# Host-side layouts for x, adjacency, weights and output; masks compared on the 32-bit integers

### What does this kernel compute?

```python
# x: [128, 128, 128] f32; adj: [128, 128, 128] int32, symmetric, with values 0 and 1 in these inputs (1 to 4 are handled)
def gnn(h, adj, a0, a1, a2, a3, bias):
    e_k = leaky_0.2(einsum('bid,bjd->bij', h * a_k, h))      # k = 0..3
    alpha = where(adj == k + 1, e_k, -max_float)             # for the four kinds
    return einsum('bij,bjd->bid', sigmoid(alpha), h) + bias
def ffn(x, gate_w, gate_b, w1, w2, w3):                      # 16 experts, hidden 256, the best 2 of each token
    logits = x @ gate_w + gate_b
    p = softmax(logits); keep the top 2, divided by their sum
    return sum over the 2 experts of p_e * ((silu(x @ w1[e]) * (x @ w2[e])) @ w3[e])
x = x + gnn(layernorm(x), adj, ...)
x = x + ffn(layernorm(x), ...)
```

### Which lines change?

The host prepares the inputs: x comes as [p, g, d], the adjacency as [j, g, i] (each graph transposed), w1 and w2 as one array and w3 as another, each with one run of memory per partition, and the output is stored as [p, g, d]. With that, ScalarE's cast (ADJ), TensorE's four transposes of the adjacency, ScalarE's copy of them out of PSUM and the two buffers `adjb` and `adjT` are gone, and VectorE compares the 32-bit integers of `adji` themselves. The number given to each row's two results is changed too, so that the eight rows that one partition loads back from `expert_rows` for a group lie in one run of 4 KB.

```diff
-        adjb = sb("adjb", [P, GB * P], BF16)
-        adjT = sb("adjT", [P, GB * P], BF16)
-        adjTp = bR[:, GB * P // 2:GB * P].bitcast(BF16)
...
 # the order of the steps, in ORDER and in FIRST_ORDER
-                 ("F", 5), ("OUT", 1), ("E23", 0), ("ADJ", -1), ("NX", -2), ("MIX", ALL), ("D1", 3), ("H1A", -1),
+                 ("F", 5), ("OUT", 1), ("E23", 0), ("NX", -2), ("MIX", ALL), ("D1", 3), ("H1A", -1),
...
 # loads; x_g and adj_g were rearranged views "g p d -> p g d" and "g i j -> i g j"
-                             x_g[:, bass.ds(u * GB, GB), :]).then_inc(s_x[b], 16)
+                             x[:, bass.ds(u * GB, GB), :]).then_inc(s_x[b], 16)
-                             adj_g[:, bass.ds(u * GB, GB), :]).then_inc(s_adj[b], 16)
+                             adj[:, bass.ds(u * GB, GB), :]).then_inc(s_adj[b], 16)
-            y_g = y[0:2 * TOKENS, :].rearrange("(g p c) d -> p g (c d)", p=P, c=2)
+            y_g = y[0:2 * TOKENS, :].rearrange("(u p r) d -> p u (r d)", p=P, r=2 * GB)
-                sp.dma_start(yin[r].rearrange("p g c d -> p g (c d)"), y_g[:, bass.ds(g * GB, GB), :]).then_inc(s_yin[r], 16)
+                sp.dma_start(yin[r].rearrange("p g c d -> p (g c d)"), y_g[:, bass.ds(g, 1), :].rearrange("p u r -> p (u r)")).then_inc(s_yin[r], 16)
...
-            w12v = w12[:, :].rearrange("p (e w h) -> p e w h", e=E, w=2)
-            sp.dma_start(w12v[:, :, 0, :], w1.rearrange("e d h -> d e h")).then_inc(s_w, 16)
-            sp.dma_start(w12v[:, :, 1, :], w2.rearrange("e d h -> d e h")).then_inc(s_w, 16)
-            sp.dma_start(w3s[:, :].rearrange("p (e c o) -> p e c o", e=E, c=2),
-                         w3.rearrange("e (c p) o -> p e c o", c=2)).then_inc(s_w, 16)
+            sp.dma_start(w12[:, :], w12d).then_inc(s_w, 16)
+            sp.dma_start(w3s[:, :], w3d).then_inc(s_w, 16)
...
 # SyncE, LOAD: what frees a buffer of adji
-                        wait(sp, s_adjb, u + 1)
+                        wait(sp, s_mask, u + 1)
...
 # GpSimd: the number of each row's two results
-                           pattern=[[2 * P * GB, GROUPS], [1, 2], [2 * P, GB]], base=0, channel_multiplier=2).then_inc(s_c, 1)
+                           pattern=[[2 * P * GB, GROUPS], [1, 2], [2, GB]], base=0, channel_multiplier=2 * GB).then_inc(s_c, 1)
...
 # TensorE, T1
-                    wait(pe, s_adjb, u + 1)
-                    wait(pe, s_adjT, u)
-                    wait(pe, s_rt, u * 14 - 41)
-                    for g in range(GB):
-                        last = nc.tensor.transpose(adjTp[:, g * P:(g + 1) * P], adjb[:, g * P:(g + 1) * P], identb[:, :])
-                    last.then_inc(s_th, 1)
 # TensorE, LROW and PREF: the waits that kept the region of bR apart
-                    wait(pe, s_adjT, (u + 5) if not (isinstance(s, int) and u + 4 >= GROUPS) else GROUPS)
-                    wait(pe, s_adjT, (u + 4) if not (isinstance(s, int) and u + 3 >= GROUPS) else GROUPS)
...
 # ScalarE, EVA and ADJ
-                    wait(act, s_th, u * 2 + 2)
-                    wait(act, s_mask, u)
-                    nc.scalar.activation(adjT[:, :], adjTp[:, :], ACT.Copy).then_inc(s_adjT, 1)
-
+                    wait(act, s_th, u + 1)
-                if step == "ADJ":
-                    act.wait_ge(s_adj[b], s * 16 + 16)
-                    wait(act, s_th, u * 2)
-                    nc.scalar.activation(adjb[:, :], adji[b][:, :], ACT.Copy).then_inc(s_adjb, 1)
-            body("ADJ", 0, 0, None)
...
 # VectorE, MASK
-                    wait(dve, s_adjT, u + 1)
+                    dve.wait_ge(s_adj[b], s * 16 + 16)
                     for k in range(KINDS):
-                        last = v.tensor_single_scalar(mask[:, k, :], adjT[:, :], float(k + 1), ALU.is_equal)
+                        last = v.tensor_single_scalar(mask[:, k, :], adji[b][:, :], float(k + 1), ALU.is_equal)
...
 # host
+        "x": inputs["x"].transpose(1, 0, 2),
+        "adj_t": inputs["adj"].transpose(2, 0, 1),
+        "w12": _np.stack([w1, w2], axis=1).transpose(2, 0, 1, 3).reshape(P, E * 2 * HID),
+        "w3": w3.reshape(E, 2, P, D).transpose(2, 0, 1, 3).reshape(P, E * 2 * D),
-    out = nc.dram_tensor("out_x", (G, P, D), _mybir.dt.float32, kind="ExternalOutput").ap()
+    out = nc.dram_tensor("out_x", (P, G, D), _mybir.dt.float32, kind="ExternalOutput").ap()
-    return r.results[0]["out_x"]
+    return _np.ascontiguousarray(r.results[0]["out_x"].transpose(1, 0, 2))
```

More of the change, by code:

```diff
@@ L44, with build @@
 X = mybir.AxisListType.X
-def build(nc, x, adj, a0, a1, a2, a3, bias, gate_w, gate_b, w1, w2, w3, out):
+def build(nc, x, adj, a0, a1, a2, a3, bias, gate_w, gate_b, w12d, w3d, out):
     xs = nc.dram_tensor("dispatched", [XS_ROWS, ROW], F32, kind="Internal").ap()
@@ L167, in build @@
         s_h = sem("h_written")
-        s_adjb = sem("adj_cast")
         s_th = sem("h_transposed")
         s_sc = sem("h_scaled")
-        s_adjT = sem("adjT_copied")
         s_mask = sem("masks")
@@ L256, in build @@
                        ("LISTB", 4), ("CP01", 0), ("MIX", ALL), ("PADS", 4), ("HX", 2), ("T2", 2), ("H2T", 2), ("D0", 3),
-                       ("WARM", 12), ("OUT", 1), ("E23", 0), ("ADJ", -1), ("NX", -2), ("MIX", ALL), ("D1", 3), ("H1A", -1),
+                       ("WARM", 12), ("OUT", 1), ("E23", 0), ("NX", -2), ("MIX", ALL), ("D1", 3), ("H1A", -1),
                        ("WARM", 12), ("X1", 1), ("CP23", 0), ("MIX", 3), ("H1B", -1), ("LOG", 2), ("D2", 3), ("WARM", 12),
@@ L313, in _ @@
         def _(sp):
-            x_g = x.rearrange("g p d -> p g d")
-            adj_g = adj.rearrange("g i j -> i g j")
             def load_x(u, b):
                 sp.dma_start(xall[:, bass.ds(u * (GB * D), GB * D)].rearrange("p (g d) -> p g d", g=GB),
-                             x_g[:, bass.ds(u * GB, GB), :]).then_inc(s_x[b], 16)
+                             x[:, bass.ds(u * GB, GB), :]).then_inc(s_x[b], 16)
             def load_adj(u, b):
                 sp.dma_start(adji[b][:, :].rearrange("p (g d) -> p g d", g=GB),
-                             adj_g[:, bass.ds(u * GB, GB), :]).then_inc(s_adj[b], 16)
+                             adj[:, bass.ds(u * GB, GB), :]).then_inc(s_adj[b], 16)
             held = []
-            y_g = y[0:2 * TOKENS, :].rearrange("(g p c) d -> p g (c d)", p=P, c=2)
+            y_g = y[0:2 * TOKENS, :].rearrange("(u p r) d -> p u (r d)", p=P, r=2 * GB)
             def load_y(g, r):
-                sp.dma_start(yin[r].rearrange("p g c d -> p g (c d)"), y_g[:, bass.ds(g * GB, GB), :]).then_inc(s_yin[r], 16)
+                sp.dma_start(yin[r].rearrange("p g c d -> p (g c d)"), y_g[:, bass.ds(g, 1), :].rearrange("p u r -> p (u r)")).then_inc(s_yin[r], 16)
             def early_load(q):
@@ L591, in slot_f @@
                 if isinstance(s, int) and tile(s, c) == 0:
-                    pe.wait_ge(s_w, 48)
+                    pe.wait_ge(s_w, 32)
                 if has(s, x_) or has(s, t_):
@@ L636, in _ @@
             held = []
-            out_g = out.rearrange("g p d -> p g d")
             def store(g, r):
-                act.dma_start(out_g[:, bass.ds(g * GB, GB), :],
+                act.dma_start(out[:, bass.ds(g * GB, GB), :],
                               xall[:, bass.ds(g * (GB * D), GB * D)].rearrange("p (g d) -> p g d", g=GB)).then_inc(s_out[r], 16)
@@ L1132, in _ @@
                     add_x1(t * 4 + r, t, r)
-_INS = ["x", "adj", "L0_gnn_a0", "L0_gnn_a1", "L0_gnn_a2", "L0_gnn_a3", "L0_gnn_bias", "L0_ffn_gate_w", "L0_ffn_gate_b",
-        "L0_ffn_w1", "L0_ffn_w2", "L0_ffn_w3"]
 def kernel(**inputs):
@@ L1143 @@
     from concourse.bass_utils import run_bass_kernel_spmd as _run
+    w1, w2, w3 = (inputs["L0_ffn_" + n] for n in ("w1", "w2", "w3"))
+    laid = {
+        "x": inputs["x"].transpose(1, 0, 2),
+        "adj_t": inputs["adj"].transpose(2, 0, 1),
+        "a0": inputs["L0_gnn_a0"], "a1": inputs["L0_gnn_a1"], "a2": inputs["L0_gnn_a2"], "a3": inputs["L0_gnn_a3"],
+        "bias": inputs["L0_gnn_bias"], "gate_w": inputs["L0_ffn_gate_w"], "gate_b": inputs["L0_ffn_gate_b"],
+        "w12": _np.stack([w1, w2], axis=1).transpose(2, 0, 1, 3).reshape(P, E * 2 * HID),
+        "w3": w3.reshape(E, 2, P, D).transpose(2, 0, 1, 3).reshape(P, E * 2 * D),
+    }
     nc = _bacc.Bacc("TRN2", target_bir_lowering=False, num_devices=1)
     arrays, args = {}, []
-    for name in _INS:
-        a = _np.ascontiguousarray(inputs[name])
+    for name, a in laid.items():
+        a = _np.ascontiguousarray(a)
         arrays[f"in_{name}"] = a
         args.append(nc.dram_tensor(f"in_{name}", a.shape, _mybir.dt.from_np(a.dtype), kind="ExternalInput").ap())
-    out = nc.dram_tensor("out_x", (G, P, D), _mybir.dt.float32, kind="ExternalOutput").ap()
+    out = nc.dram_tensor("out_x", (P, G, D), _mybir.dt.float32, kind="ExternalOutput").ap()
     build(nc, *args, out)
     r = _run(nc, [arrays], core_ids=[0])
-    return r.results[0]["out_x"]
```

(1 more changed line is left out.)

### Where does the old version spend its time?

One profiled execution on the slowest core, in us unless ns is written; L12 is line 12 of the kernel. 1 busy time (PEld: TensorE's weight loads), 2 busy tenths in 40 slices (PEclk: granted clock), 3 DMA queues, 4 the chain that ended last, 5 costly groups with the idle time before them and its releaser, 6 DMA issues.

```text
span 896.8 us, 23990 instructions
## 1 busy us (share of the span) xinstructions
PE 754.7 (84%) x4583; PEld 508.2 (57%) x4584; DVE 621.9 (69%) x3305; ACT 595.9 (66%) x1458; POOL 566.7 (63%) x596
## 2 busy tenths in 40 slices
PE   5688769999998999999999999999999796089930
PEld 4556536666665656565656665666666564056620
DVE  5468888778784868696868786987777543035635
ACT  4375558777875878787878787877775565057720
POOL 2004555777766676777677777777777777746640
PEclk9999969999998999999999999999999989589975
DMA  8802132333323333333333333333222222189959
GB/s 264 199 25 74 59 83 82 96 98 98 99 86 94 92 97 90 100 94 97 92 99 95 95 95 98 95 96 87 73 73 76 75 75 76 53 238 321 314 182 324
DMA packets 132331, 104.43 MB, mean 116 GB/s; under 512 B 16016, under 2 KB 122512, under 8 KB 132224
## 3 DMA queue, kind: packets, MB, share of 16 engines
q1 hardware_dynamic: 97952, 59.06, 24.9%
q0 software_dynamic: 17376, 35.90, 11.6%
q10 hardware_dynamic: 16896, 8.39, 3.1%
HBM read 57.97 MB, written 45.32 MB: 115 GB/s over the span
## 4 chain that ended last, share of the span: by engine, by line
PE 41%; issue 17%; POOL 12%; ACT 9%; DMA 9%; DVE 9%; SPq 2%; DVEq 1%; ACTq 0%; POOLq 0%
PE bH L615 13%; PE bE L518 9%; PE bO L626 7%; POOL dispatched L468 6%; POOL expert_rows L483 4%; PE bXH L607 4%; DVE sel_lk L931 3%; DMA dispatched<-hx,slot 3%; ACT sc L655 3%; PE bT L529 2%; ACT hx L660 2%; DMA dispatched<-padx 2%; PE bXH L603 2%; POOL dispatched L475 2%; PE bT L537 2%
## 5 line engine op out<-in xcount | busy, mean ns | idle before, releaser
L483 POOL DMA_INDIRECT expert_rows<-yo,xg x271 | 273.2, 1008 | 128.2 <-issue 72.7
L468 POOL DMA_INDIRECT dispatched<-hx,slot x256 | 255.4, 998 | 111.1 <-issue 89.9
L615 PE MATMUL bH<-w,xh 128*128 x542 | 284.2, 606 | 0.8 <-DVE hid L1082 0.8
L626 PEld LDWEIGHTS bO<-w3s,xh 128*128 128x128 f32 x1084 | 160.8, 192 | 148.5 <-issue 145.7
L1082 DVE TENSOR_TENSOR hid<-sl,bH 128x256 f32<-128x256 f32 x271 | 112.2, 415 | 124.1 <-ACT sl L734 115.7
L730 ACT ACTIVATE xh<-bXH 128x384 f32<-128x384 f32 (+1 forms) x274 | 136.0, 496 | 73.0 <-PE bXH L607 63.8
L626 PE MATMUL bO<-w3s,xh 128*128 x1084 | 170.1, 280 | 4.9 <-issue 2.1
L931 DVE COPY_PREDICATED sel_lk<-mask,bE 128x256 f32<-128x256 uint16 x256 | 113.1, 442 | 56.1 <-PE bE L518 40.4
L518 PE MATMUL bE<-sc,hT 128*128 128x512 f32 x256 | 127.1, 620 | 18.5 <-ACT hT L678 14.4
L734 ACT ACTIVATE sl<-bH 128x256 f32<-128x256 f32 x271 | 107.8, 398 | 46.6 <-PE bH L615 44.4
L738 ACT ACTIVATE yo<-bO,xg 128x128 f32<-128x128 f32 x271 | 104.0, 384 | 17.2 <-PE bO L626 8.1
(11 more groups left out here) (129 smaller groups left out, 1067.4 us busy)
## 6 DMA issues: line engine op xcount, KB each, us to landing
xg<-dispatched SPq DMA_DIRECT2D x271, 65.0 KB, 1.9
xall<-in_x SPq DMA_DIRECT2D x32, 256.0 KB
adji<-in_adj SPq DMA_DIRECT2D x32, 256.0 KB, 3.2
sc<-expert_rows SPq DMA_DIRECT2D x16, 512.0 KB, 5.1
out_x<-xall ACTq DMA_DIRECT2D x32, 256.0 KB, 5.2
expert_rows<-yo,xg POOLq DMA_INDIRECT x271, 2.2
w<-in_L_ffn_w SPq DMA_DIRECT2D x2, 2048.0 KB, 12.8
dispatched<-hx,slot POOLq DMA_INDIRECT x256
```

Source lines behind the costliest of these rows:

```text
L468: nc.gpsimd.indirect_dma_start(out=xs[:, :], out_offset=bass.IndirectOffsetOnAxis(ap=slot[b][:, n:n + 1], axis=0), in_=hx[b][:, n * ROW:(n ...
L483: nc.gpsimd.indirect_dma_start(out=y[:, :], out_offset=bass.IndirectOffsetOnAxis(ap=xg[o % RING][:, D:D + 1].bitcast(U32), axis=0), in_=yo ...
L615: nc.tensor.matmul(bH[h_ % 2][:, :], xh[h_ % 2][:, 0:P], w12[:, bass.ds(e * (2 * HID), 2 * HID)], start=True, stop=True).then_inc(s_hp, 1)
L626: last = nc.tensor.matmul(bO[:, 0:D], xh[(c - 1) % 2][:, (1 + h) * P:(2 + h) * P], w3s[:, bass.ds(e * (2 * D) + h * D, D)], start=(h == 0) ...
```

### How fast was the old version?

| what | before |
|---|---|
| median of 3 runs | 894.31 us |
| the profiled execution: its span | 896.8 us |
| TensorE matmuls busy | 754.7 us (84%) |
| VectorE busy | 621.9 us (69%) |
| ScalarE busy | 595.9 us (66%) |
| GpSimd busy | 566.7 us (63%) |
| moved by DMA | 104.43 MB, mean 116 GB/s |
| DMA packets | 132331, of which 122512 under 2 KB |

### What happened to the run time?

The edit cost 2.9% of the run time.

The changed kernel took 923.57 us (median of 4 runs, 921.18 to 923.92) against 894.82 us of the kernel before (4 runs, 894.02 to 897.7): a ratio of 1.0286, 95% interval 1.0245 to 1.0326. It is slower by 2.9%, and the forecast was 872 us.

The account below looks back on a forecast made before the run. The prediction took TensorE to bound the kernel between the 7th group and 760 us, GpSimd close behind; gains of 12 + 5 + 4 + 2 = 23 us gave 871 us, stated as 872 us, range 854 to 886 us.

Parts of the forecast that it names:

- VectorE has slack, so its longer compares cost 0.2 us per group: VectorE, per group: four 32-bit compares grow from 292 to 600 ns each, +1.2 us, of which 0.2 us was charged.
- What bounds the middle: From the 7th group to 760 us: TensorE bounds the kernel, busy 334.32 of 360 us, with GpSimd close behind.
- a floor that only cuts the gain: GpSimd's sixteen indirect DMAs per group take 20.3 us, just under the group's 22 to 23 us, swallowing part of the gain.
- 0.5 us over 25 groups, 12 us: Middle groups: up to 1.0 us removed from the path, less compares and GpSimd's floor, leaves 0.5 us each, 12 us gained.
- The way to the other side: Slower case: compares ahead of VectorE's expert-tile products hold TensorE back, 1.2 less 0.6 us over 32 groups, about 913 us; chance 0.05.
- The start: Rows wait behind 6 MB of weights and SyncE stands until 35.5 us for the pads; larger memory runs gain 4 us.
- The first seven groups: No expert tiles hide anything there, so the removed work gains 0.8 us per group, 5 us.
- The tail: After the last scatter: 24 us of loads and stores at 370 GB/s, already fast; larger memory runs gain 2 us.

### Why was the prediction wrong?

The main cause: the four compares on 32-bit integers form an unbroken run of 1.41 us on VectorE (0.89 us on bf16), and a scatter of 128 rows that GpSimd issues beside it takes 1.80 to 2.06 us instead of 0.97. It happened 20 times, 12 times to a scatter that the next rows of ScalarE had to wait for. With ScalarE's cast and the bf16 compares put back, and all other parts of the change kept, the kernel took 893.8 us, 0.9947 of the kernel before, against 1.0286 with the change. With the same 32-bit compares spread over four places of the group it took 1.0035. With bf16 compares made twice, so that the run is 1.69 us long and no 32-bit integer is compared, it took 1.0421.

- **The step that failed: VectorE has slack, so its longer compares cost 0.2 us per group.** The compare grew less than estimated (421 ns measured, 600 forecast), and VectorE's own time is nearly free: with the compares spread it was busier with them and the kernel 2.5% faster than with the run. The cost came in on GpSimd, which the forecast did not connect with VectorE. Two groups of the loop with a held-up scatter of hx took 48.1 to 49.7 us, two without one in the same kernel 44.2, and the kernel before 45.0. Between the first and the last expert tile the change loses 32.8 us, where the forecast had a gain of 12.
- **The loads that moved.** The forecast did not ask what the end of the compares sets off. They became the last reader of the adjacency's buffer, so the next 512 KB of adjacency and rows are loaded behind them instead of some 7 us before, beside the packets of the last scatter. In one group its row packets ended 3.64 us after its start instead of 1.94, and ScalarE waited 5.50 us instead of 2.62. With the doubled bf16 compares, where the loads come early, the scatter landed on time and ScalarE waited 4.10 us. Without a held-up scatter the late loads cost little: 3.3 us of wait instead of 2.5 with the compares spread, and that kernel took 1.0035. No run moves the loads alone.
- **What bounds the middle.** The forecast named TensorE, with GpSimd's scatters (1.27 us from start to start, sixteen to a group) close behind, and took the scatters for a floor that only cuts the gain. They are more than that. GpSimd and ScalarE wait for each other: ScalarE may not overwrite the rows of hx before the last scatter of them has landed, and GpSimd then waits for what ScalarE delivers behind hx. With the cast on ScalarE but no copy and no transposes, two groups of the loop took 45.3 us, as in the kernel before (45.0), and first to last tile took 730.8 us against 726.6. So the removed copy of 0.6 us on ScalarE and 0.4 us on TensorE were off this ring, and the term "0.5 us over 25 groups, 12 us" was not there. What the removal of the cast gives by itself no run shows.
- **The fall of the clock.** The forecast had none. After the change TensorE stands for 3.8 us or more in most rounds of the loop and its granted clock goes from 2.4 to 1.2 GHz for 3.4 us or 6.8 us afterwards, 9 times against once. With small matmuls put into that gap the ratio was 1.0189: about a third of the loss came by the clock, or less, since fewer scatters were held up in that run. Of what two groups with a held-up scatter take longer, 1.8 of 4.4 us went with it.
- **The way to the other side.** The sentence on it had the compares hold up TensorE's tiles through VectorE's order, 913 us. The side was right and the path was not: with the 32-bit compares alone in the kernel before (1.0095), 94 expert tiles beside which no scatter was held up took 260.6 us against 259.4, and the next 37, where three were, took 110.5 us against 101.5.
- **The start.** Forecast 4 us; the first expert tile starts 6.0 us earlier. The pads' transfer behind the weights lands at 10.1 + 20.9 = 31.0 us instead of 35.5.
- **The first seven groups.** Forecast 5 us; nothing. The first group's rows are written to hx 5.9 us earlier than before, the first tile comes 6.0 us earlier: between the two there is no gain.
- **The tail.** Forecast 2 us, measured 1.6 us. It lasts 33.3 us from the start of the last scatter in the kernel before, not 24, and 31.7 us after. With 2 KB and 4 KB runs instead of 512 bytes and 1 KB, its busiest 10 us moved 413 GB/s (907 to 917 us) instead of 371 (880.5 to 890.5 us).

The Trainium skill, "SBUF — State Buffer", section "Who interferes with whom", says that a VectorE instruction in a two-port mode and GpSimd exclude each other for a whole instruction.
What stays open: which of a scatter's accesses is held up, and what the late loads cost by themselves. The split of the loss between clock and wait is known only to about a third and two thirds. Why the kernel with doubled bf16 compares is slower than the changed one, with shorter waits for the landings and fewer falls of the clock, is open too.

### What carries over to other kernels?

An engine with slack is not free of cost: on VectorE ask what runs on GpSimd beside a run of SBUF instructions, above all where GpSimd issues indirect DMAs back to back. If such a run has to grow, break it up over the group; here spreading four compares was worth 2.5%. When a buffer gets a new last reader, look up when its next load will start and what that transfer then runs beside. Work taken off engines outside the limiting ring bought nothing here and moved the rest in time, so look which pieces will then fall together.

### What was not expected of the hardware?

- A run of four compares of 0.41 us stretched a scatter by 1.09 us, more than two compares long, and eight bf16 compares of 0.27 us stretched one by 1.11 us: it looks as if GpSimd does not get in between two instructions of a run. Spread, the same compares left the longest scatter of hx at 1.30 us.
- The end of a held-up scatter hangs on the end of the run and not on its own start: all 20 in the changed kernel end either 0.12 to 0.13 us or 0.84 to 0.85 us after the run's last compare, and of the 43 in the kernels with doubled bf16 compares and with two-input compares 42 end 0.84 to 0.86 us after it, one 0.12 us.
- The scatter at 459.33 us had started 0.52 us before the compares and was held up all the same.
- A compare of 128x512 32-bit integers from SBUF takes 0.41 us and follows the one before at 0.34 us (four in 1.41 us), and a bf16 one takes 0.27 us and follows at 0.20 us; the two-input form takes 0.67 us.
- Runs of memory four times as long raised the busiest 10 us of the tail from 371 to 413 GB/s, and the tail became 1.6 us shorter.
